# PE sums all four message accumulators in the routing stage; the second experts write straight to the output

**Profile.** The page is one execution under the profiler, slowest core; times in us unless marked ns, Lnnn a source line. Parts: engine busy times, 40 slices in busy tenths (PEclk is TensorE's granted clock), DMA queues, the critical chain, the costliest instruction groups (busy, mean ns, idle before and its releaser), DMA issues. The chain is left out here.

```text
span 4947.6 us, 83828 instructions
## 1 busy us (share of the span) xinstructions
PE 3722.4 (75%) x16502; PEld 2928.5 (59%) x16634; DVE 2244.0 (45%) x10240; ACT 1246.0 (25%) x2628; POOL 3233.9 (65%) x2248
## 2 busy tenths in 40 slices
PE   4776777777777778788887788876366639999995
PEld 3565555555555556666666666654233328888885
DVE  4445444444444445555555555554366632222221
ACT  0222222222222222222222222222011114444442
POOL 1335888888888888888888888888344424444442
PEclk8998888888888888888888888887555559999998
DMA  6995777777777777777777777776866646666666
GB/s 193 344 335 90 99 97 96 98 97 96 100 96 96 99 97 104 109 104 105 106 105 109 108 104 105 106 96 79 234 215 215 212 132 140 143 144 145 144 142 181
DMA packets 631665, 670.39 MB, mean 135 GB/s; under 512 B 64743, under 2 KB 586179, under 8 KB 631361
## 3 DMA queue, kind: packets, MB, share of 16 engines
q0 software_dynamic: 293040, 312.13, 47.1%
q1 hardware_dynamic: 324992, 348.48, 23.1%
q10 hardware_dynamic: 13584, 9.24, 0.7%
HBM read 268.15 MB, written 414.27 MB: 138 GB/s over the span
## 5 line engine op out<-in xcount | busy, mean ns | idle before, releaser
L825 POOL DMA_INDIRECT agg<-msg,sidx x1664 | 2575.1, 1548 | 543.0 <-issue 383.7
L1027 PE MATMUL bank<-rows,Cmat 128*128 (+1 forms) x3328 | 1026.2, 449 | 126.5 <-issue 85.6
L1179 ACT COPY msg<-bank 128x512 f32<-128x512 f32 x832 | 486.9, 585 | 2240.2 <-DMA agg<-msg,sidx 1959.6
L1027 PEld LDWEIGHTS bank<-rows,Cmat 128*128 128x128 f32 x3328 | 689.6, 223 | 339.0 <-issue 248.4
L893 DVE SCALAR_TENSOR_TENSOR sidx<-seen_sum,trash,srcf 128x4 int32<-128x4 f32 x416 | 92.8, 223 | 1453.5 <-DMA agg<-msg,sidx 1453.2
L1888 POOL DMA_INDIRECT x_rows_and_trash<-x_y,x_node x224 | 345.1, 1541 | 544.0 <-DVE x_y L1872 494.2
L1012 PE MATMUL bank<-Emat,pick 128*128 128x128 f32 x3328 | 529.9, 311 | 143.1 <-DVE seen L880 94.6
L876 DVE TENSOR_SCALAR Emat<-bank,srcf,wtf 128x128 f32<-128x128 f32 x1664 | 565.1, 400 | 0.0
L1012 PEld LDWEIGHTS bank<-Emat,pick 128*128 128x128 f32 x3328 | 510.4, 225 | 47.9 <-issue 17.3
L880 DVE SCALAR_TENSOR_TENSOR seen<-bank,srcf,prior 128x128 f32<-128x128 f32 x1664 | 479.8, 342 | 0.0
L1387 POOL DMA_INDIRECT expert_table<-r_z,r_pos x196 | 204.6, 1044 | 316.9 <-DVE r_pos L1492 265.0
(11 more groups left out here) (241 smaller groups left out, 4034.2 us busy)
## 6 DMA issues: line engine op xcount, KB each, us to landing
x_w<-in_L_ffn_W_dram SPq DMA_DIRECT2D x112, 512.0 KB, 4.8
agg<-zeros SPq DMA_DIRECT2D x196, 256.0 KB, 5.2
r_agg<-agg SPq DMA_DIRECT2D x196, 256.0 KB
x_zin<-expert_table SPq DMA_DIRECT2D x112, 259.0 KB, 5.0
rows<-h_rows SPq DMA_DIRECT2D x208, 128.0 KB
agg<-msg,sidx POOLq DMA_INDIRECT x1664
xn_rows<-xnr POOLq DMA_DIRECT2D x49, 256.0 KB, 4.7
xn_turned<-xnT POOLq DMA_DIRECT2D x49, 256.0 KB, 4.8
```

Source lines behind the costliest of these rows:

```text
L825: pool.indirect_dma_start(scratch["agg"][r][:, :], bass.IndirectOffsetOnAxis(ap=sidx[:, j:j + 1], axis=0), msg[:, j % (2 * BATCH), :], Non ...
L1027: mm = nc.tensor.matmul(M[p][:, (q % 2) * D:(q % 2 + 1) * D], Cmat[:, b % 2, q, :], rows[:, bass.ds(slot, 1), :], start=True, stop=True)
L1179: nc.scalar.copy(msg[:, at:at + 2, :].rearrange("p q c -> p (q c)"), M[p][:, :]).then_inc(s_msg, 1)
```

**Old kernel.**

| What | Value |
|---|---|
| time, median of 3 runs | 4953.96 us (4953.55 to 4956.38) |
| the profiled execution: its time, its span | 4949.16 us, 4947.6 us |
| PE / PEld / DVE / ACT / POOL busy, share of span | 75% / 59% / 45% / 25% / 65% |
| mean granted TensorE clock | 0.835 |
| routing loop, first and last add of the PSUM bank | about 3511 us and 3994 us |
| expert stage, first load and end | about 4065 us and 4947 us |

**Task.**

```python
x = x + gnn(xn, src, dst, edge_weight, ...) + mix(xn, ...)
# experts, on z = layernorm(x) * gamma + beta
logits = z @ Wr + br
top_vals, top_idx = top_k(logits, 2)
w = softmax(top_vals)
for e in range(8):
    y += (gelu(z @ W1[e] + b1[e]) @ W2[e] + b2[e]) * w_full[:, e]
out = x + y
```

**Modification.** In routing, PE multiplies all four accumulators into the bank, and does so for pair i+1 at the end of its work on pair i; DVE adds the bank once to x1. The five loads keep their queue, but x1 now is the only one that DVE waits for. In the second half of the expert stage POOL first gathers the rows of x1 that belong to the block into a new tile, DVE multiplies and adds in one instruction, and POOL scatters the result with a plain DMA into the output, leaving out rows past the last node. The closing copy from x1 to the output is gone.

```diff
--- before.py
+++ after.py
@@ -1347,14 +1347,12 @@
                 sp.dma_start(dst, src, allow_slow_non_contiguous=True).then_inc(s_w, 16)
 
             def load(i, u):
-                sp.dma_start(agg[2][:, u], pair_of(scratch["agg"][2], i)).then_inc(s_ld2[u], 16)
-                sp.dma_start(agg[3][:, u], pair_of(scratch["agg"][3], i)).then_inc(s_ld2[u], 16)
+                for r in range(NACC):
+                    sp.dma_start(agg[r][:, u], pair_of(scratch["agg"][r], i)).then_inc(s_ld2[u], 16)
                 sp.dma_start(xin[:, u], pair_of(scratch["x1"], i)).then_inc(s_ld[u], 16)
-                sp.dma_start(agg[0][:, u], pair_of(scratch["agg"][0], i)).then_inc(s_ld[u], 16)
-                sp.dma_start(agg[1][:, u], pair_of(scratch["agg"][1], i)).then_inc(s_ld[u], 16)
 
             def body(i, u, more=True):
-                sp.wait_ge(s_sum, 3 * i + 3)
+                sp.wait_ge(s_sum, i + 1)
                 sp.nop(nofuse=True)
                 sp.dma_start(pair_of(scratch["x1"], i), x1[:, u % 2]).then_inc(s_x1st[u % 2], 16)
                 if more:
@@ -1402,21 +1400,17 @@
 
             def gather_sums(i, u):
                 x = x1[:, u % 2]
-                dve.wait_ge(s_ld[u], 48 * visits(i, u) + 48)
+                dve.wait_ge(s_ld[u], 16 * visits(i, u) + 16)
                 if not below(i, 2):
                     dve.wait_ge(s_z, i - 1)
                     dve.wait_ge(s_x1st[u % 2], 16 * ((i - u % 2) // 2))
-                nc.vector.tensor_tensor(x, xin[:, u], agg[0][:, u], ALU.add).then_inc(s_sum, 1)
-                dve.wait_ge(s_sum, 3 * i + 1)
-                nc.vector.tensor_tensor(x, x, agg[1][:, u], ALU.add).then_inc(s_sum, 1)
-                dve.wait_ge(s_sum, 3 * i + 2)
                 dve.wait_ge(s_rest, i + 1)
-                flat = x.rearrange("p c d -> p (c d)")
-                nc.vector.tensor_tensor(flat, flat, REST[u % 2][:, :], ALU.add).then_inc(s_sum, 1)
+                nc.vector.tensor_tensor(x.rearrange("p c d -> p (c d)"), xin[:, u].rearrange("p c d -> p (c d)"),
+                                        REST[u % 2][:, :], ALU.add).then_inc(s_sum, 1)
 
             def statistics(i, u):
                 s = u % 2
-                dve.wait_ge(s_sum, 3 * i + 3)
+                dve.wait_ge(s_sum, i + 1)
                 for c in range(2):
                     last = nc.vector.bn_stats(stat[:, c, :], x1[:, s, c, :])
                 last.then_inc(s_st, 1)
@@ -1512,12 +1506,12 @@
             pe.wait_ge(s_bits, 1)
 
             def sum_rest(i, u):
-                pe.wait_ge(s_ld2[u], 32 * visits(i, u) + 32)
+                pe.wait_ge(s_ld2[u], 64 * visits(i, u) + 64)
                 if not below(i, 2):
-                    pe.wait_ge(s_sum, 3 * i - 3)
-                for r in (2, 3):
+                    pe.wait_ge(s_sum, i - 1)
+                for r in range(NACC):
                     mm = nc.tensor.matmul(REST[u % 2][:, :], ident[:], agg[r][:, u].rearrange("p c d -> p (c d)"),
-                                          start=(r == 2), stop=(r == 3))
+                                          start=(r == 0), stop=(r == NACC - 1))
                 mm.then_inc(s_rest, 1)
 
             def turn(i, u):
@@ -1561,10 +1555,12 @@
                     turn(i - 1, (u - 1) % DEPTH)
                 if not below(i, 2):
                     rank(i - 2, (u - 2) % DEPTH)
-                sum_rest(i, u)
                 if not below(i, 1):
                     logits(i - 1, (u - 1) % DEPTH)
-
+                if not (isinstance(i, int) and i == PAIRS - 1):
+                    sum_rest(i + 1, (u + 1) % DEPTH)
+
+            sum_rest(0, 0)
             over_fours(pe, body)
             turn(PAIRS - 1, (PAIRS - 1) % DEPTH)
             rank(PAIRS - 2, (PAIRS - 2) % DEPTH)
@@ -1705,6 +1701,7 @@
         share = sb("x_share", [P, 2, 2])
         node = sb("x_node", [P, 2, 2], I32)
         y = sb("x_y", [P, 2, 2, D])
+        before_y = sb("x_before", [P, 2, 2, D])
         gamma = sb("x_gamma", [P, HALF])
         beta = sb("x_beta", [P, HALF])
         H = [psum[r] for r in range(HC)]
@@ -1723,7 +1720,7 @@
         s_yb = sem("x_out_biased")
         s_y = sem("x_out_weighted")
         s_add = [[sem(f"x_added{s}{c}") for c in range(2)] for s in range(2)]
-        s_out = sem("x_out_stored")
+        s_old = [[sem(f"x_before{s}{c}") for c in range(2)] for s in range(2)]
         block = ctx.enter_context(nc.Block())
         TOTAL = 2 * BLOCKS
 
@@ -1769,12 +1766,6 @@
             for s in range(2):
                 for c in range(2):
                     sp.wait_ge(s_add[s][c], 16 * BLOCKS)
-            whole = N // 16 * 16
-            lines = 16 * (whole // 16 // 11)
-            sp.dma_start(out[0:lines * 11, :].rearrange("(a b) d -> a (b d)", b=11),
-                         scratch["x1"][0:lines * 11, :].rearrange("(a b) d -> a (b d)", b=11)).then_inc(s_out, 16)
-            sp.dma_start(out[lines * 11:N, :], scratch["x1"][lines * 11:N, :]).then_inc(s_out, 16)
-            sp.wait_ge(s_out, 32)
 
         @block.tensor
         def _(pe):
@@ -1869,25 +1860,45 @@
                 dve.wait_ge(s_yb, q + 1)
                 dve.wait_ge(s_share, q + 1)
                 for c in range(2):
-                    nc.vector.tensor_scalar(y[:, s, c, :], y[:, s, c, :], share[:, s, c:c + 1], None,
-                                            ALU.mult).then_inc(s_y, 1)
+                    if m == 0:
+                        nc.vector.tensor_scalar(y[:, s, c, :], y[:, s, c, :], share[:, s, c:c + 1], None,
+                                                ALU.mult).then_inc(s_y, 1)
+                    else:
+                        dve.wait_ge(s_old[s][c], 16 * (k - BLOCKS // 2) + 16)
+                        nc.vector.scalar_tensor_tensor(out=y[:, s, c, :], in0=y[:, s, c, :], scalar=share[:, s, c:c + 1],
+                                                       in1=before_y[:, s, c, :], op0=ALU.mult, op1=ALU.add).then_inc(s_y, 1)
             over_blocks(dve, body)
 
         @block.gpsimd
         def _(pool):
+            def gather(k, s):
+                q = 2 * k + s
+                if isinstance(k, int) and k == BLOCKS // 2 and s == 0:
+                    for ss in range(2):
+                        for c in range(2):
+                            pool.wait_ge(s_add[ss][c], 16 * (BLOCKS // 2))
+                            pool.nop(nofuse=True)
+                pool.wait_ge(s_share, q + 1)
+                pool.nop(nofuse=True)
+                for c in range(2):
+                    pool.indirect_dma_start(before_y[:, s, c, :], None, scratch["x1"][:, :],
+                                            bass.IndirectOffsetOnAxis(ap=node[:, s, c:c + 1], axis=0)
+                                            ).then_inc(s_old[s][c], 16)
+
             def body(k, s, m):
                 q = 2 * k + s
+                if m == 1:
+                    gather(k, s)
                 for c in range(2):
                     pool.wait_ge(s_y, 2 * q + c + 1)
                     pool.nop(nofuse=True)
-                    if isinstance(k, int) and k == BLOCKS // 2 and s == 0 and c == 0:
-                        for ss in range(2):
-                            for cc in range(2):
-                                pool.wait_ge(s_add[ss][cc], 16 * (BLOCKS // 2))
-                                pool.nop(nofuse=True)
-                    pool.indirect_dma_start(scratch["x1"][:, :],
-                                            bass.IndirectOffsetOnAxis(ap=node[:, s, c:c + 1], axis=0),
-                                            y[:, s, c, :], None, compute_op=ALU.add).then_inc(s_add[s][c], 16)
+                    at = bass.IndirectOffsetOnAxis(ap=node[:, s, c:c + 1], axis=0)
+                    if m == 0:
+                        pool.indirect_dma_start(scratch["x1"][:, :], at, y[:, s, c, :], None,
+                                                compute_op=ALU.add).then_inc(s_add[s][c], 16)
+                    else:
+                        pool.indirect_dma_start(out[:, :], at, y[:, s, c, :], None, bounds_check=N - 1,
+                                                oob_is_err=False).then_inc(s_add[s][c], 16)
             over_blocks(pool, body)
 
 
```

**Outcome.** New time over old: 0.9692, so faster.

| What | Before | After |
|---|---|---|
| time, median of 4 runs | 4955.02 us (4953.55 to 4956.38) | 4800.94 us (4785.18 to 4822.55) |
| ratio, 95% interval | | 0.9692 (0.9652 to 0.9732) |
| the profiled execution: its time, its span | 4949.16 us, 4947.6 us | 4785.18 us, 4783.5 us |

A forecast was written before the change was run, and what follows sets the result against it. It took routing as bound by a ring with neither PE nor DMA full, and the expert stage as filled by PE. 4954 - 90 (routing) - 44 (closing copy) + 10 (gathers) gave about 4830 us, range 4775 to 4895.

The forecast's parts named there:

- its term: Routing loop: 47 pairs times 1.9 us each, 90 us less.
- PE and DMA were not full, DVE's last add waited for PE's sum: Routing loop: PE 64% busy, DMA engines 65%; DVE's last add waits 2.63 us for PE's 3.76 us of summing.
- a mix of clocks: Routing loop: PE's clock between the present speed and full, giving 7.9 us per pair.
- Turn, rank and logits: Routing loop: PE's work per pair besides the sum, put at some 3.6 us.
- Moving two adds from DVE to PE: Routing loop: takes two of DVE's three adds, about 0.69 us each, out of the ring.
- A DMA floor of 6.4 us a pair: Routing loop: DMA's 0.65 share of 9.8 us sets a floor near 6.4 us per pair.
- The closing copy, 44 us: End of the expert stage: the copy after all compute disappears, about 44 us of the last 47.
- A ring of gather, add and scatter: Expert stage's second half: two scatters, a gather's landing, one add, about 7.6 us a block; 10 us charged over 56 blocks.
- the 5.0 us landing of a larger load: Expert stage's second half: time taken for a gather to land, 5.0 us, from the larger table load.
- this second case: Expert stage's second half, a way to a slower kernel: the gather ring runs at 8.4 us, +60 us.

The follow-up runs named there:

- the routing half: The kernel before with only the new routing stage, expert stage and closing copy as before: 4835.58 us, ratio 0.9761.
- the expert half: The kernel before with only the new expert stage (gathers, no closing copy), routing as before: 4935.99 us, ratio 0.9963.

**Why the prediction was right, and where its sizes were off.**

The direction and the time were right (4830 forecast, 4801 measured, within 4775 to 4895), and so was the mechanism in routing; the price of the gathers was wrong. That the total came so near is in part luck: with the expert stage as before, the routing half gave some 30 us more than its term, and with routing as before, the expert half gave 20 us less at the median. The main cause of the gain is that PE's sum of the accumulators no longer stands in the ring of add, statistics, normalise, transpose, rank and sum, a closed chain in which each pair waits for the one before: with the sum issued one pair ahead, and nothing else changed, the kernel took 4841.5 us against 4954.4, 113 us less, of the 119 that the whole routing half gave.

- *PE and DMA were not full, DVE's last add waited for PE's sum.* Right. With the sum issued a pair ahead and nothing else changed that wait was gone, though the sum shown still took 3.76 us at a clock of 0.66 for the stretch.
- *With four accumulators PE is busy and gets more clock; I took a mix of clocks and 7.9 us a pair instead of 9.8, 90 us in all.* Mis-sized: the routing half alone gave 119 us. The granted clock was 0.90; a pair took 6.2 us at full clock, 8 us where it dipped, and 7.3 us on average from the second interval on, against 9.7 before. That is 114 us over 47 pairs; another 8 us came from the loop's first interval, in which it fills (26.3 to 18.3 us), which the sum left out. The clock by itself is no main cause: with two products of a constant tile per pair, which raised it to 0.84, and the sum left in the ring the kernel gained 36 us, and its pairs whose sum had the full clock still took 8.0 us. But PE's new load leans on that clock: two accumulators took 3.76 us at the lower one, and four 3.68 us at the full one.
- *Turn, rank and logits: 3.6 us, by the rest of PE's busy time.* Misread: PE is busy 64% of 9.8 us, 6.3 us, and less the sum of 3.76 us that leaves 2.5. At full clock PE's work in a pair was some 5.1 us instead of the 5.5 to 6.5 estimated, and 1.1 us of waiting for ACT's copy of the transposes, for which nothing was counted, brought the pair to 6.2.
- *Moving two adds from DVE to PE.* It was counted as removed from the ring, but adds little once the sum is issued a pair ahead: with the expert stage as before the kernel took 4835.6 us with it and 4841.5 without. DVE was the pace at 7.3 us a pair without it, PE and its clock with it.
- *A DMA floor of 6.4 us a pair.* Near right: the DMA engines' busy share rose to 0.95, and with one load of five taken away the time fell by 11 us, so the DMA engines have a small part in the new pace.
- *The closing copy, 44 us.* Right within 3 us: with routing as before, and copy and gathers both gone, the expert half was worth 47 us, and the stretch from the last group of matmuls on fell by 42 us in the traces.
- *A ring of gather, add and scatter at 7.6 us a block, charged 10 us.* The ring was named rightly, its price was not: the expert half alone, with routing as before, gained 14 us, where 34 were summed. Its gathers cost 32 us at the median, and from nothing to all the gain in single executions. The step used the 5.0 us landing of a larger load as one fixed figure; even so, 0.3 us over 7.3 for 56 blocks is 17 us and not 10. A gather was in fact there 2.8 us after its start where the load of the next expert weights (512 KB) came later, and 4.5 us (median) where that load was issued right beside it. On a ring with hardly any slack that is the step from 7.3 to 8.4 us a block: from the first expert matmul to the last, the profiled execution of the whole change lost 5 us, and the slowest execution of the expert half alone some 57. The forecast had this second case, 8.4 us and 60 us, among its ways to a slower kernel, but without the load as its cause. With that load held back until the gather had landed, the expert half gained 41 us and its runs came within 7 us of each other.

The Trainium skill's page "DMA: Bandwidth & Descriptors", section "Anatomy of one DMA — SWDGE (gpsimd) path", gives about 2.0 us and 1 us more for each 436 KB; for a gather of 128 KB that is an estimate of 2.3 us. The undisturbed 2.8 us from start to use is nearer to it than the 5.0 us that the forecast took. That page of the Trainium skill, section "Queues, rings and completion order", says that each DMA engine takes turns between the queues that have work. This fits the late landing beside the weight load, which is on another queue, and that it went when the load was held back; no run here shows the turns themselves.

The 154 us are not the sum of the halves' medians, 119 and 14: the profiled execution of the whole change held its blocks at 7.34 us. Whether its other three runs differ in the same way was not traced.

**What to carry to other kernels.**

Where an engine is neither full nor idle, look for the ring that it stands in, and issue its work one turn earlier before giving it less work or a faster clock: here the order of two calls gave 113 us. When the ring is gone, count again what is nearly full, as the next limits (DVE 7.3, PE 6.2 to 8, DMA engines about 6.4 us a pair) lay close together. A gather that an engine waits for in every turn needs slack or a lead; here it also paid, by 24 us, to keep a large load from being issued beside it.

**What the runs showed of the hardware.**

Executions of one program can settle at different paces: the expert half alone ran from 4902 to 4960 us. In its slowest execution, the one that was traced, a 512 KB load issued 0.1 to 0.9 us after a gather's start went with rows that were used 4.5 us (median) after that start, in block after block; with the load held back they were used after 2.8 us, and four executions lay within 7 us. The clock of PE did not have to be full for routing to gain: at 0.66 it gained 113 us, and at 0.84 with the ring unbroken 36 us.
